# Stage outputs centred ahead of the norm, a reordered tokenizer, and three pieces of work moved to other places in a tower kernel

## The chip, the cores and the metric

The kernel runs on all 8 cores of one Trainium2 chip. Each core computes 8 of the 64 images with the same program and the same weights; nothing is exchanged between cores. The metric is the device time in microseconds of the slowest core.

## What is computed

The reference is a tokenizer and four layers, each an attention-like part and a feed-forward part, with post-norm residuals throughout:

```
h = L0_tok(x)                                   # 4 window tokens and a class token per image
h = layernorm(h + L0_attn(h))                   # a selective state space, W_out at its end
h = layernorm(h + L0_ffn(h))                    # 8 experts, top 2
h = layernorm(h + L1_attn(h))                   # 16 heads of 16, rotary, one key/value head
h = layernorm(h + L1_ffn(h))                    # ternary weights, activations rounded to int8 steps
h = layernorm(h + L2_attn(h))                   # 16 heads of 64
h = layernorm(h + L2_ffn(h))                    # three cycles of a coupling network
h = layernorm(h + L3_attn(h))                   # gated linear attention
h = layernorm(h + L3_ffn(h))                    # w1, w2 -> silu gate -> h1 -> h2 -> w3

def layernorm(x):  m = mean(x); v = var(x);  return (x - m) / sqrt(v + 1e-5)      # over C = 256
```

Per core there are 8 images x 5 tokens = 40 tokens of 256 channels. Everything but two bf16 pieces (the ternary product and the fillers) is fp32.

## The kernel before, in words

The activations lie channel by channel: `h[0]`, `h[1]`, `z`, `xc`, `sq` are tiles of 128 partitions x (2 x 40), one half for each 128 channels. `hp[i]` is the same buffer padded from 40 to 64 tokens (G), so that a matmul can put one group of 64 tokens in each half of the partitions. Weights arrive by 20-odd large transfers from SyncE's queue into five buffers, TOK, MAM, BIG, WL2 and WF3, which are reused from stage to stage; a transfer that overwrites a buffer waits for a signal of the stage before (L1779 to L1790). The small constants are one transfer into `SM` (L1764), placed behind the five transfers of patches and convolution weights.

The program has one stream for each engine, written by hand. In each stream nine functions follow each other: `tokenizer`, `state_space`, `experts`, `attention1`, `ternary`, `attention2`, `coupling`, `attention3`, `last_ffn`. The order of the instructions in each stream is the order of execution on that engine. Engines wait for each other by named signals (`S.given("z", 3)` is the third Z; `then_inc` gives a signal). The table `SHARED` at the top lists, per engine and stage, the order in which the signals are given, since several share one semaphore.

TensorE's stream holds `keep_warm(n, bank)` (L379): n matmuls of 512 columns on a tile of zeros, called fillers here. They stand ahead of waits. fp32 matmuls are recorded as two passes each. `layer` (L393) multiplies two tiles of channels by a weight and repeats the tokens three times as columns; `average` (L404) multiplies by a matrix of 1/256, which gives the mean over channels on every partition.

A norm has a part on three engines. TensorE (L410): two fillers, wait for Z, the average of Z, wait for the squares, the average of the squares; then the next stage's first six fillers and its wait for H. ACT (L1512): the square of Z, the square of the mean, then Ln and Exp for the root (`inverse_root`, L1506). DVE (L942): subtract the mean from Z, subtract the squared mean from the mean square, multiply by the root into H (L949). Z itself is written by `residual` (L952), or in the state space by L1166 and in the ternary stage by L1279.

What stands around the norms: in `experts` the gate (L613 is the pair of expert matmuls, L622 the transpose of a gated product, L629 the down projection) and at its end a copy of the sum by DVE (L1217) and four passes that add the two groups (L648). In `attention2` the q and k matmuls (L421, in `two_groups`), copies to SBUF, transposes, the scores (L738), the v matmul (L745), the transposes of the weights (L751), the products with v (L767) and the output projection (L774). In `coupling` a network of four layers is run three times: activations L1652, L1658, L1663, L1672 on ACT. Its first layer is linear in what the cycles change, so it is computed once for x and once for its twisted copy `xj1` (`c1`, `c1j`). In `attention3` gk1, gk2, q, k, v, g come from H; the products of values are L1435. `last_ffn` has w1 and w2 (L421), silu on ACT (L1708), the gate on DVE (L1470) and transposes (L879). ACT loads another table of functions by `table(...)` where a stage needs silu or gelu (L1504).

## Time and profile before

| | us |
|---|---|
| median of 3 runs | 186.26 |
| lowest run | 185.5 |
| profiled execution, its time | 187.15 |
| its span, slowest core | 185.3 |
| spans of the eight cores | 183.3 to 185.3 |
| TensorE busy, of this the 195 fillers | 174.4, 52.2 |
| DVE, ACT busy | 77.6, 53.9 |

The time of an execution is the span of its slowest core and 1.85 us around it. Times in the timeline are microseconds from the start of the span of core 7, the slowest. Matmuls overlap in the array, so the durations of groups in the timeline run into the next group; the starts are what to compare.

### The profile page before, as it was taken

What the parts mean: (1) busy time and instruction counts of PE and PEld (TensorE: products, weight loads), DVE (VectorE), ACT (ScalarE), POOL (GpSimd) and SP (SyncE); (2) the same over time, 40 slices, a digit from 0 to 9 for tenths busy, and PEclk for the clock granted to TensorE, in tenths of its full rate; (3) what the DMA queues carried; (4) which work ended last, traced back from release to release, by engine and by line L of the source; (5) the groups of instructions that cost most, each with busy time, mean ns of one, the idle gap of its engine ahead of it and who ended that gap; (6) DMA issues with size and microseconds to landing.
All of it is one profiled execution on the core that took longest, in us unless ns stands there. A gap on an engine that the chain in (4) does not pass through costs nothing.

```text
span 185.3 us, 2943 instructions; the slowest of 8 cores (183.3 to 185.3 us)
## 1 busy us (share of the span) xinstructions
PE 174.4 (94%) x1205; PEld 112.0 (60%) x1205; DVE 77.6 (42%) x257; ACT 53.9 (29%) x130; POOL 4.3 (2%) x17
## 2 busy tenths in 40 slices
PE   6989999999999999999999996999989999899981
PEld 2666786786768645457674463476458956565640
DVE  0037674535894354222534245132563732611222
ACT  2037112137320251303113222053454725401031
POOL 5000000000000000000000200000000000000000
PEclk9999999999999999999999999699999999999998
DMA  5999999999999999999999995000000000000000
GB/s 138 234 330 313 333 351 314 364 318 334 326 350 350 334 341 312 329 341 334 334 366 346 305 324 195 0 0 4 0 0 0 0 4 0 0 4 0 0 0 9
DMA packets 3570, 36.77 MB, mean 198 GB/s; under 512 B 414, under 2 KB 582, under 8 KB 1638
## 3 DMA queue, kind: packets, MB, share of 16 engines
q1 hardware_dynamic: 3558, 36.59, 59.6%
q8 instruction: 9, 0.15, 0.3%
q14 instruction: 3, 0.02, 0.0%
HBM read 36.55 MB, written 0.04 MB: 197 GB/s over the span
## 4 chain that ended last, share of the span: by engine, by line
PE 82%; DVE 7%; DMA 5%; ACT 3%; issue 1%; SPq 1%; DVEq 0%; ACTq 0%
PE bank L382 20%; PE bank L400 9%; PE bank L893 8%; PE bank L613 6%; PE bank L387 5%; PE bank L407 5%; DMA SM<-in_small 5%; PE bank L421 4%; PE bank L629 3%; PE bank L553 3%; PE bank L559 2%; PE bank L774 2%; PE bank L879 1%; PE bank L922 1%; SPq L1763 1%
## 5 line engine op out<-in xcount | busy, mean ns | idle before, releaser
L382 PE MATMUL bank<-filler 128*128 128x512 bf16 x195 | 52.2, 391 | 1.3 <-POOL filler L1726 1.3
L382 PEld LDWEIGHTS bank<-filler 128*128 128x128 bf16 x195 | 18.8, 109 | 15.7 <-issue 2.1
L1504 ACT ACT_TABLE_LOAD x12 | 15.4, 1283 | 0.9 <-PEq L1907 0.7
L893 PE MATMUL bank<-BIG,SCR 128*64 128x256 f32 x128 | 14.9, 383 | 0.6 <-DVE SCR L1457 0.6
L893 PEld LDWEIGHTS bank<-BIG,SCR 128*64 128x64 f32 x128 | 8.9, 137 | 5.2 <-issue 1.5
L613 PE MATMUL bank<-BIG,H 128*64 128x384 f32 x64 | 10.9, 489 | 0.0
L1515 ACT ACTIVATE SQ<-Z 128x80 f32<-128x80 f32 x6 | 1.6, 270 | 26.3 <-DVE Z L952 18.3
L400 PE MATMUL bank<-H,MAM 128*128 128x128 f32 (+1 forms) x72 | 8.5, 277 | 0.0
L400 PEld LDWEIGHTS bank<-H,MAM 128*128 128x128 f32 x72 | 8.2, 192 | 0.5 <-issue 0.5
L613 PEld LDWEIGHTS bank<-BIG,H 128*64 128x64 f32 x64 | 4.4, 137 | 5.0 <-issue 4.8
L407 PEld LDWEIGHTS bank<-Z,SM 128*128 128x128 f32 x32 | 4.2, 188 | 4.9 <-DVE Z L952 1.6
L400 PE MATMUL bank<-WF,TOK 128*128 128x128 f32 x48 | 6.8, 284 | 0.0
L436 PE MATMUL bank<-WL 128*128 128x288 f32 (+1 forms) x20 | 6.3, 466 | 0.4 <-DMA WL<-in_first 0.3
L400 PEld LDWEIGHTS bank<-WF,TOK 128*128 128x128 f32 x48 | 5.9, 191 | 1.0 <-DVE WF L992 0.4
L407 PE MATMUL bank<-Z,SM 128*128 128x40 f32 (+1 forms) x32 | 5.0, 283 | 1.5 <-DVE Z L956 0.7
L1714 ACT ACTIVATE SCR<-SCR 128x256 f32<-128x256 f32 x4 | 1.7, 417 | 16.0 <-DVE SCR L1462 16.0
L436 PEld LDWEIGHTS bank<-WL 128*128 128x128 f32 (+1 forms) x20 | 4.2, 221 | 2.8 <-DMA WL<-in_first 1.7
L629 PE MATMUL bank<-BIG,SCR 128*64 128x256 f32 x48 | 5.8, 385 | 0.0
L559 PEld LDWEIGHTS bank<-WF,SCR 128*128 128x128 f32 x40 | 5.1, 191 | 1.1 <-issue 0.7
L1457 DVE COPY SCR<-bank 128x256 f32<-128x256 f32 x6 | 2.5, 424 | 7.6 <-PE bank L879 7.6
L1211 DVE SCALAR_TENSOR_TENSOR SCR<-SCR,bank 128x384 f32<-128x384 f32 x4 | 2.5, 614 | 7.4 <-ACT SCR L1602 5.8
L559 PE MATMUL bank<-WF,SCR 128*128 128x8 f32 x40 | 5.0, 251 | 0.0
(335 smaller groups left out, 252.7 us busy)
## 6 DMA issues: line engine op xcount, KB each, us to landing
BIG<-in_w_exp SPq DMA_DIRECT2D x4, 2304.0 KB, 36.5
BIG<-in_w_fh SPq DMA_DIRECT2D x3, 2304.0 KB, 23.9
WL<-in_w_l SPq DMA_DIRECT2D x1, 4096.0 KB, 56.9
MAM<-in_w_l SPq DMA_DIRECT2D x1, 2192.0 KB, 26.6
MAM<-in_w_mam SPq DMA_DIRECT2D x1, 2176.0 KB, 20.1
TOK<-in_w_f SPq DMA_DIRECT2D x1, 2048.0 KB, 37.7
WF<-in_w_f SPq DMA_DIRECT2D x1, 1729.0 KB, 20.7
TOK<-in_w_tok SPq DMA_DIRECT2D x1, 1536.0 KB, 15.3
```

The source lines that it names most:

```text
L382: pe.matmul(BANK[bank], filler[:, 0:P], filler[:, :], start=True, stop=True)
L387: ins = pe.matmul(out, w[:, k, m * P:(m + 1) * P], x[:, k], start=(k == 0), stop=(k == kt - 1))
L400: ins = pe.matmul(out, w[:, k, (at + i) * P:(at + i + 1) * P], over(x[:, k], times), start=(k == 0), stop=(k == CT - 1))
L407: ins = pe.matmul(out, inv256, x[:, k], start=(k == 0), stop=(k == CT - 1))
L421: ins = pe.matmul(out[g * G:(g + 1) * G, 0:n], x[k], w[:, k, at[g]:at[g] + n], start=(start and k == 0), stop=(stop and k == kt - 1))
L436: ins = pe.matmul(BANK[m][:, 0:NP], conv_in[0:r, k, m * P:(m + 1) * P], conv_in[0:r, k, C:], start=(k == 0), stop=(k == KCT - 1))
L553: ins = pe.matmul(BANK[bank + half][:, side * HALF_DI:(side + 1) * HALF_DI], at_step[r, t], x[r], start=True, stop=True)
L559: ins = pe.matmul(tokens(BANK[1][:, m * N:(m + 1) * N])[:, :, t], hs[t][:, m * P:(m + 1) * P], tokens(c_own)[:, :, t], start=True, stop=True)
L613: ins = pe.matmul(BANK[bank][g * G:(g + 1) * G, 0:HID], x[k], w[2 * j + g][name][:, k], start=(k == 0), stop=(k == CT - 1))
L629: ins = pe.matmul(BANK[7][g * G:(g + 1) * G, 0:C], gT[j % 2][:, i, g * G:(g + 1) * G], w[2 * j + g]["W2"][:, i], start=(j == 0 and i == 0) ...
L893: ins = pe.matmul(BANK[bank + chunk][og * G:(og + 1) * G, 0:C], a[:, j, g], wh[name][:, 4 * g + j, at:at + C], start=(n == 0), stop=(n == 7))
L1504: act.preload_act_table_set(name)
```

## The change

The new kernel makes Z have mean zero before the norm. What is added to the residual is centred over its 256 output channels: the weights W_out, wo (first attention) and wo (third attention) have each row's mean subtracted by ACT; the ternary product gets a matmul with minus the mean of the weights; the experts' sum and the second attention's output get a matmul with minus the row sum (`centred_sum`); h[0] behind the tokenizer has its mean subtracted; the twisted copy in coupling too. The norm is then a multiplication by the root alone. TensorE reads Z in place of H in the next stage; its variance (`squares`) is computed among the next stage's matmuls, once with a column per token (`rstd`) and once with a row per token (`root_tok`); the root multiplies results behind the matmuls. H is still written, later, for the residual.

In the tokenizer the class token's norm moves behind the first attention's scores, shifts of two norms become matmuls into the same bank ahead of the product (`shifted`), `mod` moves behind v, and the constants are two transfers: 76 columns first, the other 1155 behind the key and value weights. Unpacking of the ternary weights moves from the tokenizer to the experts on DVE. Fillers go from 195 to 141.

```diff
 # TensorE
-            def norm(i, banks):
-                keep_warm(2, 0)
-                pe.wait_ge(*S.given("z", i + 1))
-                average(BANK[banks[0]][:, 0:N], z, "mean")
+            def squares(i, bank):
                 pe.wait_ge(*S.given("sq", i + 1))
-                average(BANK[banks[1]][:, 0:N], sq, "msq")
+                for k in range(CT):
+                    for g in range(2):
+                        pe.matmul(BANK[bank][g * G:(g + 1) * G, N:N + 1], sqp[:, k], sm("inv256"), start=(k == 0), stop=(k == CT - 1))
+                wide(BANK[bank], lambda k: inv256, lambda k: sq[:, k], CT, "msq", apart=G)
+
+            def wide(bank, w, x, kt, signal=None, at=0, apart=N, rows=slice(0, P)):
+                out, times = several(bank, at, N, apart)
+                for k in range(kt):
+                    ins = pe.matmul(out[rows], w(k), over(x(k), times), start=(k == 0), stop=(k == kt - 1))
+                if signal:
+                    ins.then_inc(S[signal], 1)
+
+            def shifted(bank, w, shift, n, at=0, only=range(CT)):
+                for i in only:
+                    out, times = several(bank, i * n, n, CT * n)
+                    for k in range(CT):
+                        vector = sm(shift, k).unsqueeze(1).to_broadcast([P, times, n])
+                        pe.matmul(out, w[:, k, (at + i) * P:(at + i + 1) * P], vector, start=(i == 0 and k == 0), stop=False, ...)
+
+            def centred_sum(out, w, sums):
+                pe.matmul(out, sums.to_broadcast([P, P]), over(sm("both_mean"), CT), start=True, stop=False, skip_group_check=True)
+                for m in range(CT):
+                    ins = pe.matmul(out[:, m * N:(m + 1) * N], w[:, m * P:(m + 1) * P], sm("both"), start=False, stop=(m == CT - 1), ...)
...
 # tokenizer
-                keep_warm(8, 0)
                 pe.wait_ge(*S.given("kv_w_in", 16))
-                keep_warm(4, 0)
-                pe.wait_ge(*S.given("pen", CT))
+                shifted(BANK[0], w["la_wq"], "la_ln_q_b", NW)
+                average(BANK[7][:, 0:1], z[:, :, 0:1], "cls_mean")
+                keep_warm(2, 1)
...
+                pe.wait_ge(*S.given("cls_sq"))
+                average(BANK[1][:, 0:1], sq[:, :, 0:1], "cls_var")
                 pe.wait_ge(*S.given("la_exp", CT))
...
-                layer(BANK[5], w["ga_wkv"], lon, NW, "gv", at=CT)
-                keep_warm(6, 7)
+                layer(BANK[7], w["ga_wkv"], lon, NW, "gv", at=CT, onto=True)
+                layer(BANK[5], w["mod"], lo, NW, "mod")
+                keep_warm(2, 0)
                 pe.wait_ge(*S.given("gagg"))
...
 # state_space
                 layer(BANK[1], w["W_in"], h[0], N, "res_in", at=DIT, m=DIT)
+                average(BANK[7][:, 0:N], h[0], "h0_mean")
...
 # experts
-                keep_warm(6, 6)
-                pe.wait_ge(*S.given("h", 1))
+                pe.wait_ge(*S.given("z", 1))
                 two_groups(BANK[6], x, wr, CT, NE, at=(0, 0)).then_inc(S["gate"], 1)
+                squares(0, 5)
...
 # attention1
                 narrow(BANK[2][0:HD1, 0:N], 0)
-                narrow(BANK[2][0:HD1, N:2 * N], 1).then_inc(S["k1_in"], 1)
-                layer(BANK[3], w["wq"], h[0], N, "q1")
-                narrow(BANK[0][0:HD1, 0:N], 2).then_inc(S["v1_in"], 1)
+                narrow(BANK[2][0:HD1, N:2 * N], 1)
+                narrow(BANK[2][0:HD1, 2 * N:3 * N], 2).then_inc(S["kv1_in"], 1)
+                squares(1, 1)
+                layer(BANK[3], w["wq"], z, N, "q1")
+                keep_warm(4, 0)
...
 # ternary
+                squares(2, 1)
+                average(BANK[0][:, 0:1], bias_in, "bias_mean")
+                keep_warm(6, 3)
                 pe.wait_ge(*S.given("x_scale"))
...
 # attention2
-                two_groups(BANK[2], x, w["wq"], CT, 512).then_inc(S["q2"], 1)
+                for k in range(CT):
+                    for g in range(2):
+                        ins = pe.matmul(BANK[2][g * G:(g + 1) * G, :], x[k], w["wq"][:, k, g * HALF3:(g + 1) * HALF3], ...)
+                    if k == 0:
+                        squares(3, 1)
...
                 ins.then_inc(S["v2"], 1)
+                keep_warm(4, 0)
                 for half in range(2):
                     pe.wait_ge(*S.given(f"p2_{half}"))
...
 # coupling
-                layer(BANK[2], w["cn1"], h[1], N, "c1")
+                wide(BANK[2], lambda k: w["cn1"][:, k, 0:P], lambda k: z[:, k], CT, apart=2 * N)
+                squares(4, 1)
+                wide(BANK[2], lambda k: w["cn1"][:, k, P:], lambda k: z[:, k], CT, "c1", at=N, apart=2 * N)
...
+                wide(BANK[0], lambda k: inv256, lambda k: xj1[:, k], CT, "xj_mean")
...
-                    keep_warm(8, 5)
-                    pe.wait_ge(*S.given("c1_act", c + 1))
-                    second()
+                    keep_warm(7, 5)
+                    second(c)
...
 # last_ffn
                         two_groups(BANK[bank + chunk], x, wf[name], CT, C, at=(at, HALF3 + at)).then_inc(S[name], 1)
+                        if bank == 2 and chunk == 0:
+                            squares(6, 7)
...
 # DVE
-            def norm(i, banks, out):
-                mean, msq = (BANK[b][:, 0:N] for b in banks)
-                dve.wait_ge(*S.given("mean2", i + 1))
-                tt(xc, z, over(mean, CT), ALU.subtract).then_inc(*did())
-                dve.wait_ge(*S.given("msq", i + 1))
-                tt(var, msq, mean2, ALU.subtract).then_inc(*did("var"))
+            def norm(i, out):
                 dve.wait_ge(*S.given("rstd", i + 1))
-                tt(out, xc, over(rstd, CT), ALU.mult).then_inc(*did("h"))
+                tt(out, z, over(rstd, CT), ALU.mult).then_inc(*did("h"))
...
 # tokenizer
-                dve.wait_ge(*S.given("cls_mean"))
-                tt(xc[:, :, 0:1], z[:, :, 0:1], over(BANK[7][:, 0:1], CT), ALU.subtract).then_inc(*did("cls_xc"))
...
-            def scaled(out, name, gain, shift, signal):
+            def scaled(out, name, gain, signal):
                     dve.wait_ge(*S.given(f"{name}_rstd"))
                     for m in range(CT):
-                        stt(out[:, m], n_xc[:, m], sm(gain, m), n_rstd, ALU.mult, ALU.mult).then_inc(*did())
-                    dve.wait_ge(*did.latest())
-                    for m in range(CT):
-                        ts(out[:, m], out[:, m], sm(shift, m), None, ALU.add)\
+                        stt(out[:, m], n_xc[:, m], sm(gain, m), n_rstd, ALU.mult, ALU.mult)\
                             .then_inc(*did(signal if m == CT - 1 else None))
...
 # state_space
+                dve.wait_ge(*S.given("h0_mean"))
+                tt(h[0], h[0], over(BANK[7][:, 0:N], CT), ALU.subtract).then_inc(*did())
                 dve.wait_ge(*S.given("u"))
...
 # experts
+                    if j == 1:
+                        dve.wait_ge(*S.given("packed_in", 16))
...
+                        ts(wT[:, :], wenc[:, :], -1.0, None, ALU.add).then_inc(*did("wT"))
+                    if j == 2:
+                        reduce(W_MEAN[:, 6:8], wT[:, :].rearrange("p (c o) -> p c o", c=2), ALU.add).then_inc(*did())
...
 # attention1
+                dve.wait_ge(*S.given("rstd", 2))
+                tt(kv1.rearrange("p (a n) -> p a n", a=3), tiles(BANK[2][0:HD1], N, 3), over(rstd[0:HD1], 3), ALU.mult)...
...
 # ternary
+                dve.wait_ge(*S.given("rstd", 3))
+                ts(amax, amax, root_tok[0:N], 1e-5, ALU.mult, ALU.max).then_inc(*did())
+                ts(amax, amax, 1.0 / 127.0, None, ALU.mult).then_inc(*did())
+                dve.reciprocal(asc, amax).then_inc(*did())
+                tt(asc, asc, root_tok[0:N], ALU.mult).then_inc(*did("x_scale"))
...
 # coupling
+                dve.wait_ge(*S.given("rstd", 5))
+                tt(p0, tiles(BANK[2], N), over(rstd, CT), ALU.mult).then_inc(*did("c1_scaled"))
+                norm(4, x)
...
 # attention3
+                tt(v3, padded(BANK[6], 4), over(root2, 4), ALU.mult).then_inc(*did())
+                tt(sg3, padded(BANK[7], 4), over(rstd, 4), ALU.mult).then_inc(*did("g3_scaled"))
+                norm(5, h[0])
...
 # ACT
-                act.wait_ge(*S.given("mean", i + 1))
-                act_fn(mean2, BANK[bank][:, 0:N], ACT.Square).then_inc(*did("mean2"))
-                act.wait_ge(*S.given("var", i + 1))
-                inverse_root(rstd, lnv, var, "rstd")
+                act.wait_ge(*S.given("msq", i + 1))
+                inverse_root(root_all, ln_all, BANK[bank][:, 0:N + 1], "rstd")
+
+            def row_sums(w, tiles_of_it, at):
+                for k in tiles_of_it:
+                    act_fn(w[:, k], w[:, k], ACT.Identity, accum_out=W_MEAN[:, at + k:at + k + 1]).then_inc(*did())
+
+            def less_mean(w, kt, at, signal, summed=False):
+                if not summed:
+                    row_sums(w, range(kt), at)
+                act_fn(W_MEAN[:, at:at + kt], W_MEAN[:, at:at + kt], ACT.Copy, scale=-1.0 / C).then_inc(*did())
+                for k in range(kt):
+                    act_fn(w[:, k], w[:, k], ACT.Identity, bias=W_MEAN[:, at + k:at + k + 1])...
...
 # experts
+                act.wait_ge(*S.given("l1_w_in", 16))
+                less_mean(weight(TOK, W_L1, "wo", base=N_F1), 2, 4, "wo1_centred")
+                act.wait_ge(*S.given("down", PAIRS))
+                act_fn(acc_s, BANK[7][:, 0:C], ACT.Identity, accum_out=row_sum[:, 0:1]).then_inc(*did("moe_acc"))
...
 # attention1
                 act_fn(s1e, s1e, ACT.Exp).then_inc(*did("s1_exp"))
+                act.wait_ge(*S.given("l3_w_in", 16))
+                less_mean(weight(MAM, W_L3, "wo"), 4, 0, "wo3_centred")
-                norm(2, 0)
+                norm(2, 1)
...
 # last_ffn
-                    act_fn(f1s[:, cols], f1x[:, cols], ACT.Silu).then_inc(*did("f1_silu"))
+                    act.wait_ge(*S.given("rstd", 7))
+                    act_fn(f1s[:, cols], f1x[:, cols], ACT.Silu, scale=root_tok).then_inc(*did("f1_silu"))
...
 # SyncE
-            sync.dma_start(SM[:, :], small).then_inc(S["small_in"], 16)
+            sync.dma_start(SM[:, 0:N_NARROW], small[:, 0:N_NARROW]).then_inc(S["small_in"], 16)
             sync.dma_start(TOK[:, 0:n_kv], w_tok[:, 0:n_kv]).then_inc(S["kv_w_in"], 16)
+            sync.dma_start(SM[:, N_NARROW:], small[:, N_NARROW:]).then_inc(S["patterns_in"], 16)
             sync.dma_start(TOK[:, n_kv:N_TOK], w_tok[:, n_kv:]).then_inc(S["tok_w_in"], 16)
```

## Rows read from the trace of the kernel before

**Rows 1.** The header of the page.
```profile
span 185.3 us, 2943 instructions; the slowest of 8 cores (183.3 to 185.3 us)
```
**Rows 2.** Timeline, norm behind the experts: start us, us, engine line operation, shapes, idle before.
```profile
83.18 0.24 DVE L952 TENSOR_TENSOR Z<-bank,H 128x80 f32<-128x80 f32 x1 [0.73 <-PE bank L648]
...
83.47 0.64 PE L407 MATMUL bank<-Z,SM 128*128 128x40 f32 x4
...
85.46 0.24 DVE L949 TENSOR_TENSOR H<-XC,ST 128x80 f32<-128x80 f32 x1 [0.67 <-ACT ST L1510]
```
**Rows 3.** Timeline, norm ahead of the experts and their first matmuls.
```profile
61.20 0.64 PE L407 MATMUL bank<-Z,SM 128*128 128x40 f32 x4
...
63.51 0.40 PE L421 MATMUL bank<-SM,H 128*64 128x8 f32 x8
...
69.05 0.55 PE L622 MATMUL bank<-SM,SCR 128*128 128x128 f32 x3
```
**Rows 4.** Timeline, first attention, its score matmul.
```profile
89.45 0.84 PE L679 MATMUL bank<-SCR,SM 128*128 128x200 f32 x4
```
**Rows 5.** Timeline, second attention.
```profile
102.33 0.64 PE L407 MATMUL bank<-Z,SM 128*128 128x40 f32 x4 [0.25 <-DVE Z L1279]
...
104.70 3.66 PE L421 MATMUL bank<-WL,H 128*64 128x512 f32 x24
...
109.78 0.68 PE L738 MATMUL bank<-SCR 64*64 64x40 f32 x32 [0.17 <-DVE SCR L1290]
...
113.81 0.67 PE L751 MATMUL bank<-SM,SCR 128*128 128x128 f32 x4 [1.48 <-DVE SCR L1309]
```
**Rows 6.** Timeline, norm ahead of the ternary stage, and its scale matmul.
```profile
96.34 0.27 ACT L1515 ACTIVATE SQ<-Z 128x80 f32<-128x80 f32 x1 [4.26 <-DVE Z L952]
...
100.05 0.63 PE L702 MATMUL bank<-SM,SCR 40*128 40x40 f32 x4
```
**Rows 7.** The page, costliest groups (count, busy us, mean ns, idle before) and transfers.
```profile
L1504 ACT ACT_TABLE_LOAD x12 | 15.4, 1283 | 0.9 <-PEq L1907 0.7
...
L1714 ACT ACTIVATE SCR<-SCR 128x256 f32<-128x256 f32 x4 | 1.7, 417 | 16.0 <-DVE SCR L1462 16.0
...
MAM<-in_w_l SPq DMA_DIRECT2D x1, 2192.0 KB, 26.6
```
**Rows 8.** Output projection on core 1, then core 7; core 7's window 115 to 120 (granted clock third last).
```profile
L774 PE MATMUL bank<-WL,SCR 128*64 128x256 f32 x16 | 1.9, 385 | 0.0
...
L774 PE MATMUL bank<-WL,SCR 128*64 128x256 f32 x16 | 3.0, 551 | 0.0
...
115.00:120.00 5.00, 5.00 (x52) 2.57 (x51) 0.47 (x2) 0.30 (x1) 0.00 (x0) 0.66 0.01 5
```
**Rows 9.** Timeline, coupling: its norm, then two activations of the first cycle.
```profile
121.30 0.64 PE L407 MATMUL bank<-Z,SM 128*128 128x40 f32 x4
...
124.84 0.48 ACT L1652 ACTIVATE SCR<-bank,SM 128x40 f32<-128x40 f32 x2 [0.28 <-PE bank L400]
...
126.56 0.29 ACT L1658 ACTIVATE SCR<-bank,SM 128x40 f32<-128x40 f32 x1 [1.08 <-PE bank L387]
```
**Rows 10.** Timeline, third attention, then last FFN: the norm ahead, the operation named.
```profile
137.53 0.64 PE L407 MATMUL bank<-Z,SM 128*128 128x40 f32 x4 [0.53 <-DVE Z L1387]
...
146.91 1.31 DVE L1435 TENSOR_TENSOR SCR<-bank,SCR 128x200 f32<-128x200 f32 x4 [0.79 <-PE bank L851]
...
153.87 0.64 PE L407 MATMUL bank<-Z,SM 128*128 128x40 f32 x4
...
160.04 0.44 PE L879 MATMUL bank<-SM,SCR 128*128 128x128 f32 x2
```
**Rows 11.** Timeline, tokenizer; then the window between the two (PE, PEld, DVE, ACT, POOL).
```profile
8.89 2.21 PE L436 MATMUL bank<-WL 128*128 128x288 f32 x8 [0.26 <-DMA WL<-in_first]
...
16.50 0.95 DVE L999 SCALAR_TENSOR_TENSOR SCR<-SCR,SM 128x288 f32<-128x288 f32 x2 [0.58 <-ACT SCR L1510]
...
11.10:16.50 5.40, 4.70 (x29) 3.82 (x30) 3.52 (x12) 3.36 (x10) 0.00 (x0) 1.00 1.01 332
```

More of the change, by code:

```diff
@@ L348, in tower @@
         coup = [c_(N) for _ in range(CYCLES - 1)]
-        pre0, pre1, jpre, scaled, prod_j, mix_s, mix_b = (c_(CT, N) for _ in range(7))
+        pre0, pre1, jpre, scaled, prod_j, mix_s, mix_b, p0, q0 = (c_(CT, N) for _ in range(9))
         both_c, slope_x, slope_j, base_x, base_j, gft = (c_(N) for _ in range(6))
@@ L778, in attention2 @@
                 pe.wait_ge(*S.given("acc2"))
-                for m in range(CT):
-                    ins = pe.matmul(BANK[6][:, m * N:(m + 1) * N], acc2[:, m * P:(m + 1) * P], sm("both"), start=True, stop=True)
-                ins.then_inc(S["r2"], 1)
-                norm(4, (0, 1))
+                centred_sum(BANK[6][:, 0:CT * N], acc2, row_sum[:, 0:1]).then_inc(S["r2"], 1)
+                keep_warm(2, 0)
             def coupling():
                 w = {n: weight(WF3, W_F3, n) for n in W_F3}
-                keep_warm(6, 2)
@@ L790, in coupling, with second @@
+                wide(BANK[0], lambda k: inv256, lambda k: xj1[:, k], CT, "xj_mean")
                 pe.wait_ge(*S.given("gsum"))
                 product(BANK[4][:, 0:B], w["gc1"], 0, gsm, CT).then_inc(S["gc"], 1)
-                pe.wait_ge(*S.given("xj"))
-                layer(BANK[3], w["cn1"], xj1, N, "c1j")
-                def second():
-                    product(BANK[5][:, 0:N], w["cn2"], 0, cn_a, CT).then_inc(S["c2"], 1)
+                def second(c):
+                    out, times = several(BANK[5], 0, N, N)
+                    for k in range(CT):
+                        pe.wait_ge(*S.given("c1_act", CT * c + k + 1))
+                        ins = pe.matmul(out, w["cn2"][:, k], over(cn_a[:, k], times), start=(k == 0), stop=(k == CT - 1))
+                    ins.then_inc(S["c2"], 1)
@@ L807, in coupling @@
+                second(0)
                 pe.wait_ge(*S.given("gc_act"))
```

449 lines of the change are left out of this document (251 added, 198 removed).

## The prediction

> **What bounds the kernel now.** I read the header of the page first: the profiled execution spans 185.3 us on its slowest core [rows 1], and the time around the span is 187.15 - 185.3 = 1.85 us. TensorE counts as busy nearly all the time, but 195 of its matmuls are fillers, which compute nothing; so busy time tells little, and the timeline, stage by stage, tells what each stage waits for. The stages hand over to each other through the same few instructions. In the norm behind the experts [rows 2] the reader should see the residual sum Z end at 83.42, the first averaging matmul start at 83.47, and the normalised H end only at 85.70. Nothing that uses H runs in these 2.2 us. Call S the start of that first averaging matmul in each stage. All seven norms have this form, so some 16 us of the span are norms that stand between two stages. In the rest two things bound: long rows of fp32 matmuls (experts, second attention, last FFN), and in the short stages the chain over DVE and ACT, with fillers in TensorE's queue timed to it.
>
> **The change part by part.** All times are against the profiled execution. Weights are centred ahead, so that Z already has mean zero; the next stage's matmuls read Z at S, and the root of the variance is multiplied in behind them. What remains of the norm is "squares": eight passes with 64-wide weights and one column, and four with 128-wide weights. The eight gate passes, alike in weights, take 0.40 us [rows 3]; four averaging passes take 0.64 with their tail [rows 2], some 0.5 in a queue (0.12 a pass). So squares costs 0.9 us of TensorE. Ln and Exp are what DVE idles for before it writes H, 0.67 us [rows 2]. The root is there at S + (matmuls queued ahead) + 0.9 + 0.7.
>
> *Experts.* The gate starts 2.31 us after S and the first transpose 7.85 after S [rows 3]; between them TensorE has one row of matmuls. The gate now starts at S, squares stands between it and the expert matmuls: 2.31 - 0.9 = 1.4 saved. The gate's logits wait for the root at S + 0.4 + 0.9 + 0.7 = 2.0, which is before H was there, so DVE's chain doesn't become late. Ternary unpacking comes into this stage; DVE has only a product and a copy for each pair of experts, and I cost it at nothing. Without that cover its five instructions and two more for the mean would cost about 2 us.
>
> *Expert and second attention sums.* Two copies move from DVE to ACT with a row sum, and one matmul of 80 columns is added: 0.2 on TensorE, 0 to 0.4 for the row sum, whose price no row shows. I take 0.3 twice, -0.6; bounds -0.4 and -1.2.
>
> *First attention.* The matmuls from H's end to the score matmul stay: 89.45 - 85.70 = 3.75 [rows 2, 4]. They start 85.70 - 83.47 = 2.23 sooner, but squares (0.9) and four more fillers of 512 columns (0.9, at 0.45 ns a column, from 8192 columns in 3.66 us [rows 5]) are queued among them: +0.4. The scaling of k, v and q on DVE lies beside the fillers. Bounds -0.2 and 1.2.
>
> *Second attention.* Its first matmul starts 2.37 after S and the scores 7.45 after [rows 5], with 24 passes in one row between. Squares goes in behind the first half of q: 2.37 - 0.9 = 1.45. The scaled copies of q and k wait for the root, at S + 0.9 + 0.9 + 0.7 = 2.5, when the k matmuls still run. Bounds 0.5 and 2.
>
> *Ternary.* The scale matmul starts 3.7 after S [rows 6], taking the start of ACT's square as S. Now: transposes 0.4, squares 0.9, bias mean 0.5, six fillers 1.35, so 3.15; the scale itself, four small DVE steps of some 0.18 behind the root, is ready at about 2.75. That saves 0.55; two added passes, and four fillers behind the last matmul against some 0.6 of DVE work beside them, take 0.3: +0.25. A danger lies before it: ACT now centres the third attention's output weights, eight instructions of 128 x 256 at 0.42 [rows 7] and a small one, 3.6 to 3.8 us, in a gap of 4.26 [rows 6]. Behind them in ACT's queue stands the square of Z, and the root waits for it. If each of four row sums cost 0.3 more, ACT would be 0.7 late. Bounds -0.5 and 0.6.
>
> *The clock.* Behind the v matmul TensorE waits 1.48 us without a filler [rows 5]. On core 7 the mean granted clock from 115 to 120 is then 0.66, so part of it is spent at the lower level, and sixteen matmuls of the output projection take 3.0 us; on core 1, 1.9 [rows 8]. The slowest core ends 2.0 behind the fastest [rows 1]. Four fillers now stand in that wait. I take 1.5, between the 1.1 of those matmuls and 2.0; bounds 0 and 2.0.
>
> *Coupling.* ACT's activation of the second layer starts 5.26 after S [rows 9]. Here the new limit is a table load: it ran beside the end of the norm, and now must wait for the root at S + 0.55 + 0.9 + 0.7 = 2.15 and take its own 1.28 [rows 7]; so ACT is free at 3.45, and the first two activations (0.48 for both [rows 9]) end at 3.95. TensorE's queue: first half of cn1 0.55, squares 0.9, second half 0.5, c1j 1.0, mean of xj 0.5, the global net's matmul 0.5, the second layer 0.5: 4.45 and a handover. That saves 0.7. Wider matmuls and one filler less in the two later cycles I take as cancelling; bounds 0 and 1.2.
> The load shows no further cost: twelve loads have 0.9 us of idle time before them in all, 0.7 of it the first's [rows 7], and the activation behind this one waited only 0.28 us, for TensorE [rows 9]. The Trainium skill, "ScalarE: Activation LUTs", section "What ACT_TABLE_LOAD costs", adds a drain of about 1.38 us to every switch, by which an estimate would be 2.7 us here; the trace doesn't bear it out.
>
> *Third attention.* The products of values start 9.38 after S [rows 10]. The first matmul gains the same 2.37 less 0.9 for squares; DVE then scales v, g and h (three of about 0.3) between the last score factor and these products, of which 0.3 isn't hidden behind the score matmuls: +1.2. Bounds 0.3 and 1.5.
>
> *Last FFN.* The first transpose starts 6.17 after S [rows 10]. Root at S + 0.9 + 0.9 + 0.7 = 2.5, table load 1.28, silu 0.42 and as much for the product: 4.7. TensorE alone gives 6.17 - 2.37 + 0.9 = 4.7. So +1.4, with the load and TensorE level; bounds 0.7 and 1.5.
>
> *Tokenizer.* From the end of the convolution, 11.10, to the scaling of the patches, 16.50, pass 5.4 us, of which DVE works 3.52 [rows 11]. The constants needed first are 76 columns of 1231 and are now there before it ends; both halves are copied at once, and means stand before squares. DVE's work is about the same, now with few waits: 3.6 and handovers, 4.2: +1.2. A first kv matmul that needs only the first half, and q without its shift, give 0.5. The class variance now stands before the sum of exponentials: -0.45 (four passes). Behind the local output, four short DVE instructions (patch outputs, shifts) leave the path to the key matmul: +0.9. `mod`, moved between v and the class projection, takes 0.5 back. Sum 1.65; the new shift matmuls lie where fillers were. Bounds 0.5 and 2.2. ACT's centring of W_out falls into its waits here and before u; its cover is about 1 us.
>
> *State space.* The mean of h[0] is four averaging passes in a queue without a wait: -0.5 (bounds -0.2, -0.8).
>
> Sum: 1.65 - 0.5 + 1.4 - 0.6 + 0.4 + 0.25 + 1.45 + 1.5 + 0.7 + 1.2 + 1.4 = 8.85. So 187.15 - 8.85 = 178.3 against the profiled execution. That lies 0.9 above the median of the runs, 186.26, from which 177.4 would follow. I take 178.0.
>
> **The rivals.**
> A, the root takes the norm's place. If scaled outputs are waited for as H was, only the stages with long rows of matmuls and the clock gain: 1.4 + 1.45 + 1.4 + 1.5 - 0.6 - 0.5 = 4.65, time 182.5. For it: Ln and Exp stay on the path. Against: the root at S + 2.0 to 2.5 is no later than H was, and the matmuls have been done by then.
> B, the clock isn't cured, or falls once elsewhere: 178.0 + 1.5 = 179.5, twice 181. For it: 195 fillers become 141. Against: a wait of 1.48 preceded the fall, and I find none as long in the new queues.
> C, centring by ACT is late: the third attention's weights land 26.6 after their issue [rows 7], which follows the experts' S at 61.20, so near 88; ACT wants them at 96.34 - 4.26 = 92.1 [rows 6], less the 2.7 gained till then, 1.4 later. 3 us late gives 181.
> D, a table switch costs more where it stands on the path: by another load's length in coupling and the last FFN, 2 x 1.28, 180.6. Against: [rows 9]. The skill's page named above would give this case its two drains.
> E, the other side: without the norms' fillers the clock falls at each norm. At 1.5 a fall, the price from rows 8, six use up 8.85, and seven give 178.0 + 10.5 = 188.5, slower than before. It needs waits of TensorE as long as that of rows 5, while Z's readers start at S.
>
> **How the numbers follow.** Forecast 0.62; A 0.09; B 0.15; C 0.05; D 0.05; E 0.04. A measurement of this kernel can tell about 2% from no change, 3.7 us, so faster is below 182.5. Forecast, B, C, D and half of A lie there: 0.91; I take off 0.03 for several at once: faster 0.88, within 2% 0.08, slower 0.04. The range goes from 175.2 (both attentions, coupling and tokenizer at their better bounds, 2 to 3 more) to 181.8, with B twice, or C or D, inside.
>
> **What would show it.** Right: the first reader of Z in TensorE starts within 0.1 us of Z's end in every stage; squares takes 0.9; the granted clock stays 1.00 from 100 to 125 on all cores, and the cores' spans agree within 0.7 us; the first silu of the last FFN follows its table load without a gap. Wrong: waits over 0.5 us of the scaling instructions for the root (A), a granted clock under 1.00 in mid-kernel (B, E), ACT busy with W or waiting for it when the third Z is written (C), idle time on ACT behind a load (D).

## The result, and the profile after

The changed kernel took 179.71 us in its profiled execution (span 177.9, core 1) and 179.48 in another; the kernel before took 185.5 and 186.26 beside it, and 187.15 in its own profiled execution. The ratio is 0.966, 95% interval 0.957 to 0.975: faster, by 3.4%. Three further executions of the changed kernel, 197.75 to 202.25 us, had two cores at a mean granted clock of 0.83 to 0.84; such executions, which the kernel before has too, are left out here and below. The forecast was 178.0, the range 175.2 to 181.8. So the gain is real and 1.5 us short of the forecast.

Most of what was forecast is there. The page of the changed kernel, its header, the granted clock of slice after slice, and the fillers:

```profile
span 177.9 us, 3027 instructions; the slowest of 8 cores (175.4 to 177.9 us)
...
PEclk9999999699999999999999999999999999999999
...
L392 PE MATMUL bank<-filler 128*128 128x512 bf16 x141 | 38.7, 392 | 1.3 <-POOL filler L1840 1.3
```

The cores lie 2.5 us apart, and the one slice in which the clock is below full is the eighth, 31.1 to 35.6 us, not the middle of the kernel as before [rows 8].

The timeline on core 1, from the first residual sum to the experts' first transpose, answers to [rows 2, 3] (columns as there):

```profile
60.79 0.24 DVE L1221 TENSOR_TENSOR Z<-bank,H 128x80 f32<-128x80 f32 x1 [1.77 <-PE bank L635]
...
61.11 0.41 PE L456 MATMUL bank<-SM,Z 128*64 128x8 f32 x8
61.39 0.40 PE L441 MATMUL bank<-SM,SQ 128*64 128x1 f32 x8
61.72 0.70 PE L432 MATMUL bank<-SQ,SM 128*128 128x120 f32 x4
62.35 5.38 PE L655 MATMUL bank<-BIG,Z 128*64 128x384 f32 x32
62.46 0.30 ACT L1606 ACTIVATE ST<-bank,SM 128x41 f32<-128x41 f32 x1 [1.12 <-PE bank L432]
62.79 0.24 ACT L1608 ACTIVATE ST<-ST 128x41 f32<-128x41 f32 x1
63.13 0.23 DVE L1226 TENSOR_SCALAR SCR<-bank,ST 128x8 f32<-128x8 f32 x1 [2.10 <-ACT ST L1608]
...
67.66 0.55 PE L664 MATMUL bank<-SM,SCR 128*128 128x128 f32 x3
...
94.53 0.27 ACT L1613 ACTIVATE SQ<-Z 128x80 f32<-128x80 f32 x1 [0.74 <-DVE Z L1004]
...
97.51 0.63 PE L745 MATMUL bank<-SM,SCR 40*128 40x40 f32 x4
...
99.86 1.08 PE L768 MATMUL bank<-WL,Z 128*64 128x512 f32 x4
...
105.91 0.68 PE L794 MATMUL bank<-SCR 64*64 64x40 f32 x32 [0.17 <-DVE SCR L1373]
...
108.39 1.04 PE L392 MATMUL bank<-filler 128*128 128x512 bf16 x4
109.93 0.67 PE L808 MATMUL bank<-SM,SCR 128*128 128x128 f32 x4 [0.51 <-DVE SCR L1392]
...
118.46 1.28 ACT L1602 ACT_TABLE_LOAD   x1
119.76 0.55 ACT L1771 ACTIVATE SCR<-SCR,SM 128x40 f32<-128x40 f32 x2
...
150.13 1.28 ACT L1602 ACT_TABLE_LOAD   x1
151.43 0.91 ACT L1822 ACTIVATE SCR<-SCR,ST 128x256 f32<-128x256 f32 x2
...
152.59 0.44 PE L934 MATMUL bank<-SM,SCR 128*128 128x128 f32 x2 [0.34 <-DVE SCR L1567]
```

Z ends at 61.03 and the gate's matmuls start at 61.11; squares stands between them and the expert matmuls and takes 61.39 to 62.35, 0.96; the first transpose comes 6.55 after S where it came 7.85 after [rows 3]. The rest of the fence shows other steps in the same way. Second attention: scores 6.05 after S (before 7.45), and the four fillers behind v leave 0.51 of the wait of 1.48 [rows 5]. Ternary: the scale matmul 2.98 after the square of Z (before 3.71 [rows 6]); ACT had finished its centring 0.74 before. Coupling and last FFN: the activation follows its table load within 0.02 us. DVE's scalings do stand idle for the root: 2.10 us ahead of the gate's logits (L1226), and 2.40, 1.22, 2.06 and 2.11 in the first attention, the ternary stage, coupling and the third attention. The prediction had named waits over 0.5 as the sign of rival A; what they cost is the question of e4.

The missing part lies in the tokenizer. The same view, from the convolution's end to the row that reads the local output's norm:

```profile
8.80 2.21 PE L471 MATMUL bank<-WL 128*128 128x288 f32 x8 [0.30 <-DMA WL<-in_first]
...
15.00 0.95 DVE L1055 SCALAR_TENSOR_TENSOR SCR<-SCR,SM 128x288 f32<-128x288 f32 x2
...
27.46 1.08 PE L425 MATMUL bank<-WF,SM 128*128 128x32 f32 x8
28.37 1.03 PE L397 MATMUL bank<-XC,TOK 128*128 128x1 f32 x8
29.27 0.59 PE L392 MATMUL bank<-filler 128*128 128x512 bf16 x2
30.05 1.70 PE L410 MATMUL bank<-WF,TOK 128*128 128x128 f32 x8 [0.19 <-DVE WF L1048]
...
32.39 0.90 PE L537 MATMUL bank<-WF 128*128 128x32 f32 x4
```

The first leg gained a little more than forecast: 11.01 to 15.00 is 3.99 us, where it was 5.4 [rows 11], so 1.4 instead of 1.2. But the eight passes at 30.05 take 1.70 us; eight such passes take 1.16 on core 4. Windows of core 1, then of core 4 (length, busy time of PE, PEld, DVE, ACT, POOL, then the granted clock, third from the end):

```profile
28.00:30.00 2.00, 1.86 (x15) 1.36 (x14) 0.83 (x5) 1.26 (x6) 0.00 (x0) 1.00 1.00 323
30.00:32.00 2.00, 1.95 (x11) 1.95 (x12) 0.40 (x2) 0.50 (x3) 0.00 (x0) 0.62 1.02 341
32.00:34.00 2.00, 2.00 (x11) 2.00 (x11) 0.45 (x2) 0.16 (x2) 0.00 (x0) 0.52 0.98 369
...
30.00:32.00 2.00, 2.00 (x19) 1.94 (x18) 0.45 (x2) 0.46 (x3) 0.00 (x0) 1.00 0.92 295
```

On cores 0, 1 and 3 TensorE is at the lower level, 1.2 GHz, for most of 30 to 34; the other five stay at 2.4. From the convolution's end to the first W_in matmul the three take 26.9 us, the others 25.4: a fall costs 1.5. The three end at 177.7 to 177.9, the others at 175.4 to 176.5. Ahead of the fall TensorE has no wait worth the name: it counts as busy 1.86 of 2.00 us. But it runs eight passes of 32 columns, eight of one column and two fillers. In the trace of before, on core 1, the passes of one column stand elsewhere (25.89), and nine fillers lie between 28 and 32.

### The profile page after: what moved, and what is told of

Same layout as the page of the kernel before. It is cut to its first block, busy times and chain, and to the rows that moved or that the text cites. A ratio compares the mean times of both kernels' runs of the same rounds, so it can differ in the third digit from the quotient of the medians.

```text
span 177.9 us, 3027 instructions; the slowest of 8 cores (175.4 to 177.9 us)
## 1 busy us (share of the span) xinstructions
PE 168.3 (95%) x1221; PEld 111.9 (63%) x1221; DVE 77.3 (43%) x256; ACT 62.2 (35%) x154; POOL 4.6 (3%) x19
## 4 chain that ended last, share of the span: by engine, by line
PE 79%; DVE 8%; ACT 5%; DMA 4%; issue 3%; SPq 1%; DVEq 0%; ACTq 0%
PE bank L392 14%; PE bank L410 9%; PE bank L948 8%; PE bank L655 6%; PE bank L432 5%; DMA WL<-in_first 4%; PE bank L671 3%; PE bank L594 3%; PE bank L600 2%; PE bank L506 2%; PE bank L456 2%; PE bank L934 1%; PE bank L471 1%; PE bank L978 1%; PE bank L514 1%
## 5 line engine op out<-in xcount | busy, mean ns | idle before, releaser
L392 PE MATMUL bank<-filler 128*128 128x512 bf16 x141 | 38.7, 392 | 1.3 <-POOL filler L1840 1.3
L392 PEld LDWEIGHTS bank<-filler 128*128 128x128 bf16 x141 | 13.1, 107 | 12.3 <-issue 3.3
L655 PE MATMUL bank<-BIG,Z 128*64 128x384 f32 x64 | 10.9, 489 | 0.0
L410 PEld LDWEIGHTS bank<-WF,TOK 128*128 128x128 f32 x48 | 6.7, 215 | 1.6 <-DVE WF L1048 0.7
L655 PEld LDWEIGHTS bank<-BIG,Z 128*64 128x64 f32 x64 | 4.4, 137 | 5.1 <-issue 4.8
L1606 ACT ACTIVATE ST<-bank,SM 128x41 f32<-128x41 f32 (+1 forms) x8 | 2.3, 293 | 10.5 <-PE bank L432 9.8
L410 PE MATMUL bank<-Z,MAM 128*128 128x128 f32 x48 | 5.8, 277 | 0.0
L410 PEld LDWEIGHTS bank<-Z,MAM 128*128 128x128 f32 x48 | 5.5, 192 | 0.1
L1004 DVE TENSOR_TENSOR Z<-bank,H 128x80 f32<-128x80 f32 x4 | 1.0, 242 | 10.5 <-PE bank L448 7.1
L432 PE MATMUL bank<-SQ,SM 128*128 128x120 f32 x28 | 4.9, 299 | 0.0
```

The costliest lines, as they stand in the source:

```text
L392: pe.matmul(BANK[bank], filler[:, 0:P], filler[:, :], start=True, stop=True)
L410: ins = pe.matmul(out, w[:, k, (at + i) * P:(at + i + 1) * P], over(x[:, k], times), start=(k == 0 and not onto), stop=(k == CT - 1), skip ...
L432: ins = pe.matmul(out[rows], w(k), over(x(k), times), start=(k == 0), stop=(k == kt - 1))
L655: ins = pe.matmul(BANK[bank][g * G:(g + 1) * G, 0:HID], x[k], w[2 * j + g][name][:, k], start=(k == 0), stop=(k == CT - 1))
```

## The experiments

The question was whether this fall is the whole shortfall, what brings it on, and whether the other terms are right or only add up. e1 to e4 came first, then e5 to e8, then e9 to e12.

**e1, wider matmuls in the tokenizer.**

```diff
-                average(BANK[1][:, 0:NW], lo, "lo_mean")
+                out, times = several(BANK[1], 0, NW, NW)
+                for k in range(CT):
+                    ins = pe.matmul(out, inv256, over(lo[:, k], times), start=(k == 0), stop=(k == CT - 1))
...
-                    ins = product(BANK[3][:, i:i + 1], w["ga_wq"], i, xc[:, :, 0:1], CT)
+                    out, times = several(BANK[3], i, 1, CT)
+                    for k in range(CT):
+                        ins = pe.matmul(out, w["ga_wq"][:, k, i * P:(i + 1) * P], over(xc[:, k, 0:1], times), ...)
```

> The changed kernel, with the two averages of the local output sent as 96 or 128 columns (the 32 repeated) and the class query as 128 repeated columns instead of one; no filler is added. In the changed kernel the granted clock of three cores falls behind this stretch (27.4 to 29.3 us on core 1), where TensorE counts as busy but few columns run. Theory 1 (the forecast's miss is this fall, 1.5 us on the slowest core, and it comes from the few columns there): the clock stays 1.00 from 28 to 38 on all cores, the slowest core's span falls from 177.9 to 176.4, the time from 179.7 to about 178.2. Rival 1a (the fall comes from the wait for the local norm behind it, or from something outside this stretch): three or so cores still fall, 179.7. Rival 1b (the fall isn't the price, another term was mis-sized): the clock is cured and the time stays within 0.4 of 179.7.

178.10 to 178.38 in five runs; ratio to before 0.9515 (0.949 to 0.954); the granted clock is 1.00 from 28 to 36 on all eight cores, and they end within 0.7 us, 175.8 to 176.5. The stretch on core 1:

```profile
26.94 0.71 PE L525 MATMUL bank<-WF,SM 128*128 128x128 f32 x4
27.49 0.61 PE L530 MATMUL bank<-WF,SM 128*128 128x128 f32 x4
27.94 1.06 PE L536 MATMUL bank<-XC,TOK 128*128 128x128 f32 x8
28.83 0.59 PE L392 MATMUL bank<-filler 128*128 128x512 bf16 x2
29.61 1.16 PE L410 MATMUL bank<-WF,TOK 128*128 128x128 f32 x8 [0.18 <-DVE WF L1056]
```

From the first average to the start of the two fillers it takes 1.89 us, against 1.81 with the narrow operands. So columns that nobody reads cost 0.08 us, the clock stays up, and the time is the forecast's. The windows of core 1, as above:

```profile
28.00:30.00 2.00, 1.81 (x14) 1.31 (x14) 1.22 (x6) 1.35 (x6) 0.00 (x0) 1.00 1.00 313
30.00:32.00 2.00, 2.00 (x19) 1.94 (x19) 0.23 (x1) 0.22 (x1) 0.00 (x0) 1.00 1.00 332
```

TensorE counts as busy for 1.81 us of the first window, no more than the 1.86 ahead of the fall; what differs is the columns. Theory 1 holds; rivals 1a (another place) and 1b (another price) fall.

**e2 and e3, the fillers behind v:** taken out of the changed kernel, and put alone into the one before.

```diff
                 ins.then_inc(S["v2"], 1)
-                keep_warm(4, 0)
```

> The changed kernel without the four fillers behind the v matmul of the second attention. Theory 2 (these fillers are what cures the fall in the second attention): the granted clock falls again on some cores between 112 and 118, and the sixteen matmuls of the output projection take about 3.0 us there instead of 1.95; time 179.7 + 1.1 to 1.5 where such a core is also one that fell in the tokenizer, otherwise 179.7 to 180.5. Rival 2 (the wait behind v is now short enough without them, or the fillers delay what follows): clock 1.00, time 179.7 or up to 0.3 less.

> The kernel before, with only the four fillers behind the v matmul of the second attention added. Theory 2: the fall at 115 to 119 goes on every core, the spans of the cores come to 183.3 to 184, and the time falls by 1.5 to 2.0 (from the slowest core's 185.3 to 183.3 at best), which is the term of the clock by itself. Rival 2: no change, 186 to 187, or the fall appears at another place.

e2: 179.45 to 180.6. The wait of 1.48 is back on every core, and the clock falls behind it on two of the eight, 1 and 4. Transposes and output projection on core 1, which fell, then on core 0 of the same execution, which didn't:

```profile
108.10 0.68 PE L807 MATMUL bank<-SM,SCR 128*128 128x128 f32 x4 [1.47 <-DVE SCR L1391]
...
111.42 2.65 PE L830 MATMUL bank<-WL,SCR 128*64 128x256 f32 x16
...
108.00 0.68 PE L807 MATMUL bank<-SM,SCR 128*128 128x128 f32 x4 [1.48 <-DVE SCR L1391]
...
110.47 1.95 PE L830 MATMUL bank<-WL,SCR 128*64 128x256 f32 x16
```

The time of e2 hardly moves, since these two cores end at 177.6, and core 5, which fell in the tokenizer, at 177.4.

e3: 185.32 to 187.26, ratio 0.992 (0.988 to 0.997), which is some 1.4 us. In its profile no window is below 1.00 in mid-kernel on any core, and the spans are 182.9 to 183.8; that execution took 185.62, against 187.15 for the kernel before: 1.53. Theory 2 holds for this place, and the term of the clock, 1.5, had the right size for it. In two runs of e3, 187.13 and 187.26, one or two cores still end at 185.1 to 185.5 with a mean clock of 0.984 to 0.991; no trace of these was kept, so what delayed them is open.

**e4, a root that waits for nothing.** The root is taken from a constant, so the scaling by the variance is left out.

```diff
-                act.wait_ge(*S.given("msq", i + 1))
-                inverse_root(root_all, ln_all, BANK[bank][:, 0:N + 1], "rstd")
+                inverse_root(root_all, ln_all, sm("one").to_broadcast([P, N + 1]), "rstd")
```

> The changed kernel with the root of each stage norm taken from a constant, so that it is there soon after Z and waits for no variance; the averages of the squares still run on TensorE, so its queues are the same. It leaves out the scaling by the variance. Theory 3 (the root is late for nothing but the two activations behind a table load): 0.3 to 0.5 saved in coupling and 0.2 to 0.4 in the last FFN, 0 to 0.2 in each other stage, 0.5 to 1.5 in all, time 178.2 to 179.2. Rival A (the root has taken the norm's place): 0.7 or more in each of six stages, 4 us or more, time 175.7 or less.

178.89 in its profiled execution, in which three cores (2, 4 and 5 this time) fell in the tokenizer; the five others end at 174.9 to 175.8. From residual sum to residual sum, against e1 and as in the table below, it gains 0.33 in coupling, 0.11 in the third attention, 0.16 in the last FFN (0.2 to 0.4 was expected), and nothing (0.01) in experts, first and second attention and ternary: 0.6 in all. Rival A, the root in the norm's place, is refuted: most of the time for which DVE stands idle for the root costs nothing. Coupling on core 1, with the load done early:

```profile
114.50 1.28 ACT L1602 ACT_TABLE_LOAD   x1
...
116.24 0.55 ACT L1772 ACTIVATE SCR<-SCR,SM 128x40 f32<-128x40 f32 x2 [0.45 <-DVE SCR L1408]
```

**e5, the changed kernel again.**

> The changed kernel as it is, beside the next three, which have the widened matmuls of e1. Theory 1: the granted clock falls again between 30 and 34 on some cores, not always the same ones, and the time stands 1.3 to 1.5 above that of e1, 179.4 to 179.8. Rival 1c (the fall was an accident of one execution): no core falls and the time is that of e1, 178.2.

179.19 to 179.30 in four runs. Two cores fell between 28 and 34, 3 and 4, and took 26.9 from the convolution to W_in where the six others took 25.4. A third, core 5, is the slowest at 177.4, and its clock is full there. What delayed it is rival C (ACT on core 5):

```profile
90.52 0.42 ACT L1619 ACTIVATE MAM<-MAM 128x256 f32<-128x256 f32 x1 [2.24 <-DMA MAM<-in_w_l]
...
94.11 0.25 ACT L1613 ACTIVATE SQ<-Z 128x80 f32<-128x80 f32 x1
```

The third attention's weights landed 31.0 us after their issue, 25.5 to 28.9 on the other cores here and in the execution first shown. ACT waited 2.24 for them, was still centring when Z was written at 92.32, and squared it at 94.11: the ternary stage took 6.67 from Z to Z instead of 5.2.

In the three other runs one core each (6, 7 and 0) ends last, at 177.4 to 177.5 with a mean clock of 0.987 to 0.989, where the cores that fell in the traces have 0.988 to 0.990; in the run of 179.48 it is core 3, at 177.7 and 0.990. So all six runs of the changed kernel have at least one such core, and rival 1c falls.

**e6, one transfer of constants**, on top of e1.

```diff
-            sync.dma_start(SM[:, 0:N_NARROW], small[:, 0:N_NARROW]).then_inc(S["small_in"], 16)
+            sync.dma_start(SM[:, :], small).then_inc(S["small_in"], 16)
...
-            sync.dma_start(SM[:, N_NARROW:], small[:, N_NARROW:]).then_inc(S["patterns_in"], 16)
```

> e1 with the constants in one transfer of 1231 columns, at the place of the narrow one, ahead of the key and value weights. Theory (the narrow transfer is worth a part of the tokenizer's first leg): in e1 the constants land at 9.0, over 1 us before the convolution ends; in one transfer they land near 11, behind it, so the averages of the patches start 0.3 to 0.8 later and the time rises by as much, 178.5 to 179.0. Rival 1 (the constants are hidden either way): within 0.2 of e1. Rival 2 (the key and value weights, now behind 0.6 MB more, become late for the shift matmuls): 1.0 or more, 179.3 and up.

179.18 to 180.82; the tokenizer from the convolution's end to W_in takes 26.26 instead of 25.48 in the median of the cores, 0.78 more (0.4 to 1.0 on single ones). ACT's first copy now starts when the constants land (core 4; in e1 at 10.21, released by TensorE):

```profile
11.06 0.41 ACT L1643 ACTIVATE SCR<-bank 128x288 f32<-128x288 f32 x1 [9.04 <-DMA SM<-in_small]
```

The theory has the size; the lowest run lies 0.2 above its range of times. Rival 1 falls, and so does rival 2, as the shift matmuls don't wait for their weights.

**e7, a longer queue on TensorE**, on top of e1: `keep_warm(4, ...)` as the last line of `squares`.

> e1 with four more fillers, 0.9 us of TensorE, right behind the squares of each of the seven stage norms; the root is not delayed by them. Theory (TensorE's queue from Z on is what bounds the start of each stage): 0.9 lost in experts, both matmul rows of the second and third attention, and the ternary stage, 0.6 to 0.7 in coupling and the last FFN, where ACT's chain has 0.2 to 0.3 more, 0.3 to 0.9 in the first attention: 5.5 in all, 4.5 to 6.0, time 182.7 to 184.2. Rival A' (root, ACT and DVE chains are the limit now, and TensorE has room): under 2.5, time below 180.8.

183.50 to 183.61, 5.3 above e1. Stage by stage: 0.86 in experts, 0.84 first attention, 0.85 ternary, 0.86 second attention, 0.53 coupling, 0.74 third attention, 0.69 last FFN. Rival A' falls. With e4 this places the bound: TensorE's row of matmuls from Z on, nearly everywhere; the root bounds coupling and the last FFN, behind a table load, by less than 0.4, and the third attention by 0.1. In the first attention and the ternary stage the row ends in four and six fillers, timed to DVE's scalings, so that the two are level there: in the profile first shown DVE is ready at 85.64 and 97.38, and TensorE goes on at 85.69 and 97.51.

**e8, later weights by force**, on top of e1: the four row sums done twice.

```diff
                 act.wait_ge(*S.given("l3_w_in", 16))
+                row_sums(weight(MAM, W_L3, "wo"), range(4), 0)
+                act.wait_ge(*did.latest())
                 less_mean(weight(MAM, W_L3, "wo"), 4, 0, "wo3_centred")
```

> e1 with the four row sums of the third attention's output weights done twice on ACT in the first attention, 1.6 to 1.8 us more. In e1 ACT idles 0.74 between the end of its centring and the third Z. Theory (that gap is all the cover there is, and the scale of the ternary stage waits for the root): the square of the third Z starts 0.9 to 1.1 late, and the time rises by as much, 179.1 to 179.4. Rival (TensorE's queue decides in the ternary stage too): 0 to 0.4.

179.54 and 181.26, where 179.1 to 179.4 was expected. On cores 0 to 5 of the profiled execution the third Z is 6.05 ahead of the fourth, in e1 5.20, so 0.85 is lost, a little under the expected 0.9 to 1.1. On core 1 the square comes 0.93 behind the end of Z, 92.84, and the scale matmul 3.81 after the transposes of Z (92.89), where e1 has 2.95:

```profile
93.77 0.25 ACT L1621 ACTIVATE SQ<-Z 128x80 f32<-128x80 f32 x1
...
96.70 0.63 PE L753 MATMUL bank<-SM,SCR 40*128 40x40 f32 x4
```

So the gap of 0.74 is all the cover that this centring has, as rival C had it, and a root that comes later is paid for in this stage: the rival, 0 to 0.4, falls. In the run of 181.26, and in e6's of 180.82, one core ends some 2 us behind the others, with a mean clock of 0.986 and 0.990. Both kernels have the widened matmuls; no trace of these runs was kept, so a fall elsewhere remains possible.

**e9 and e10, one half of e1 each:** the two averages, and the class query alone.

> The changed kernel with only the two averages of the local output widened (eight passes of 32 columns become 96 or 128); the class query keeps its eight passes of one column. Theory 1 (few columns over the whole stretch of 1.8 us let the clock fall): widening either half is enough on all or nearly all cores, clock 1.00 from 28 to 36, slowest span about 176.5, time 178.2 to 178.5. Rival 1d (the passes of one column decide): the fall stays on two or three cores, 179.4 to 179.8.

> The counterpart: only the class query is widened, eight passes of one column become 128 columns; the averages stay at 32. Theory 1: no fall or one core, 178.2 to 178.5. Rival 1e (the averages decide): the fall stays on two or three cores, 179.4 to 179.8.

e9: 178.05 to 179.12, e10: 177.93 to 178.54. Neither profile has a core below 1.00 between 28 and 36, and in the eight runs together no core has a mean clock below 0.993. Either half cures it; rivals 1d and 1e fall. From the convolution to W_in it takes 25.48 in e9 and 25.39 in e10, and 25.39 on cores of the changed kernel that don't fall, so widening the query alone cost nothing. e9's 179.12 is no clock: its core 3 waited 2.28 us for the third attention's weights, as core 5 did in e5.

**e11, the centring moved** to the second attention, on top of e1.

```diff
                 act_fn(q2, tiles(BANK[4], P, 4), ACT.Copy).then_inc(*did("q2c"))
+                act.wait_ge(*S.given("l3_w_in", 16))
+                row_sums(weight(MAM, W_L3, "wo"), range(4), 0)
+                sums = did.latest()
...
                     .then_inc(*did("o2c"))
+                less_mean(weight(MAM, W_L3, "wo"), 4, 0, "wo3_centred", summed=sums)
```

> e1 with the centring of the third attention's output weights moved from ACT's first attention to two gaps of its second attention: the row sums behind the copy of q (idle 2.58 us in e1), the subtraction behind the copy of the outputs (idle 2.12). In e5 one core's weights landed 31.0 after their issue and its third norm began 1.5 late; in e1 one core lost 0.5 in that way. Theory C2 (the arrival of these weights is what delays the third norm on some cores): the ternary stage takes 5.2 from Z to Z on every core, the cores' spans lie within 0.8, time 178.0 to 178.3, and no undisturbed run above 178.5. Rival (the moved instructions are late in their new places): 0.3 to 1.0 slower, seen as idle time behind ACT at the weights' transposes or the residual sum of the second attention.

177.91 to 178.18 in six runs, ratio 0.953 (0.950 to 0.957); the ternary stage takes 5.2 on every core, and they end within 0.7. Its new places on core 1:

```profile
103.56 0.41 ACT L1627 ACTIVATE MAM<-MAM 128x256 f32<-128x256 f32 x1
103.87 0.19 ACT L1627 ACTIVATION_READ_ACCUMULATOR MAM<-MAM 128x1 f32 x1
...
110.36 1.71 ACT L1637 ACTIVATE MAM<-MAM,W_MEAN 128x256 f32<-128x256 f32 x4
112.35 0.38 ACT L1768 ACTIVATE SCR<-bank 128x256 f32<-128x256 f32 x1 [0.28 <-PE bank L839]
```

The sum behind it still waits 0.28 for TensorE, so nothing is late. This is the steadiest version, and no run of it is above 178.2; its interval overlaps that of e1.

**e12, fillers in place of columns:** `keep_warm(1, 0)` ahead of the wait for the local output's squares and ahead of that for the class query.

> The changed kernel with two fillers more in the tokenizer in place of wider matmuls: one ahead of the average of the local output's squares, one ahead of the class query. Theory 1 (any columns in that stretch cure the clock): no fall; but a filler is 0.22 us in TensorE's queue where a wider matmul costs nothing, so 0 to 0.3 above e1, 178.2 to 178.6. Rival 1f (two fillers are too few): one to three cores fall, 179.4 or more.

178.06 to 178.72, no core falls, and the tokenizer takes 25.48, as in e1. The two fillers cost 0.09: they lengthen the stretch up to the old fillers from 1.81 to 2.08 us on core 1, and the wait for the local norm behind it, 0.19 in the changed kernel, takes up most of that. Rival 1f falls.

## Why the prediction was short, and where its steps were off

The step that failed is the one that set rival B aside: "a wait of 1.48 preceded the fall, and I find none as long in the new queues". The new queues were searched for waits. The new fall has none ahead of it; it comes behind passes of 32 and of one column, from which the change had taken the fillers. So the 1.5 us gained in the second attention were given back in the tokenizer, on two or three cores of each of the two profiled executions of the changed kernel, and the time is that of the slowest core. 178.0 + 1.5, "falls once elsewhere", is what was measured. With the fall cured, e1, the time is 178.2.

The other terms can be read without the clock by setting e3 against e1, neither of which has a fall: 185.62 - 178.23 = 7.4, predicted 8.85 - 1.5 = 7.35. By stage, each the median over eight cores of the time between the starts of two residual sums (tokenizer: from the convolution's end to W_in):

| stage | e3 | e1 | gained | predicted |
|---|---|---|---|---|
| tokenizer | 27.19 | 25.48 | 1.71 | 1.65 |
| state space | 22.66 | 22.88 | -0.22 | -0.5 |
| experts and their sum | 22.28 | 21.27 | 1.01 | 1.4 - 0.3 |
| first attention | 12.88 | 12.21 | 0.67 | 0.4 |
| ternary | 5.97 | 5.20 | 0.77 | 0.25 |
| second attention and its sum | 17.39 | 16.37 | 1.02 | 1.45 - 0.3 |
| coupling | 16.21 | 15.97 | 0.24 | 0.7 |
| third attention | 16.35 | 15.45 | 0.90 | 1.2 |
| last FFN to the end | 31.75 | 30.66 | 1.09 | 1.4 |

The total is right partly by luck, because errors cancel. The mis-sized terms:

- Ternary, 0.25 predicted, 0.77 measured, outside the bounds of -0.5 and 0.6. The scale comes 0.73 sooner, not 0.55, and the 0.3 for added passes and fillers behind it doesn't appear: from the scale matmul to the end of the stage it is 1.98 before and 1.94 after.
- Coupling, 0.7 predicted, 0.24 measured. The chain through the table load gains 0.58 up to the second layer's activation (5.26 to 4.68). The two later cycles "taken as cancelling" give 0.23 back: 10.67 from that activation to Z before, 10.90 after.
- Third attention and last FFN, 0.3 too much each. Up to the operations named they gain 0.98 and 1.20. Another 0.1 goes in nearly every stage at Z itself: the averages started 0.05 behind the end of Z [rows 2], the new readers 0.08 to 0.17 behind it (0.05 in the ternary stage). That was no term of the sum; "within 0.1" was too tight.
- First attention, 0.4 predicted, 0.67 measured, and the state space, 0.5 lost predicted, 0.22 measured, lie inside their bounds; they weren't taken apart.

The rest by its own tests: squares took 0.96 (0.9); the root came 1.9 to 2.5 after S, and waiting for it cost time only in three stages, 0.6 in all (e4), so DVE's idle time of over 0.5 was a sign that doesn't show rival A; the first centred sum cost 0.27, against 0.3 (from the fillers ahead of it to Z 1.27 before, 1.54 after). The row sum, whose price no row showed, reads as an activation of 0.40 us and a reading of the accumulator of 0.19 that overlaps the next one: four follow each other every 0.40, and behind the last the reading ends 0.09 after the activation. The ternary unpacking was hidden: from the experts' first transpose to Z it is 14.13 before and 14.39 after, no more than the 0.27 of the centred sum.

Rival D: the loads at 118.46 and 150.13 take 1.28, and an activation starts 0.02 behind each. The Trainium skill, "ScalarE: Activation LUTs", section "What ACT_TABLE_LOAD costs", adds a drain to each switch, some 1.4 us more by its figure; on this path the trace has no room for one, and e4, which takes both loads off the path, gains 0.5 in these two stages.

Rival E was refuted: no norm shows a fall in any profile. Rival C didn't decide the first profile, but it exists: e5 and e9 each had one core on which the ternary stage took 1.5 us longer for these weights. The estimate that they "land near 88" was right for most cores, and left out how far one transfer's time spreads.

## What to carry to other kernels

When fillers are taken out, look for falls of the clock not only behind waits, and on all cores: here a stretch of narrow matmuls that counts as busy on the page fell on one to three of eight. Repeating an operand's columns cured it for 0.09 us or nothing. A norm's scale can wait behind the matmuls that follow it, and is then worth what it frees in TensorE's queue; and work that hangs on a late transfer belongs where the slowest core's transfer still has slack, which one profile of one core doesn't show.

## What was not expected of the hardware

- The granted clock fell with TensorE counted busy for 1.86 of 2.00 us ahead of it (core 1), and on other cores each time: 0, 1, 3 in the first profile, 3 and 4 in e5, 2, 4 and 5 in e4, 5 in e2. In e2 a wait of 1.48 stood on all eight cores and the clock fell behind it on two.
- The same transfer of 2.2 MB took 25.5 to 31.0 us on different cores of two executions of the same program.
- Four activations with a row sum follow each other every 0.40 us, and the four on the same tiles without it, with a bias, take 1.71: the sum itself costs only at the end of a row.
